# Recurrence of an eight-core attention and mixture kernel: chunks of 64 tokens against chunks of 32, one head per quarter of the array

**Profile.** One profiled execution on the slowest core, in us unless ns is written; L12 is line 12 of the kernel. 1 busy time (PEld: TensorE's weight loads), 2 busy tenths in 40 slices (PEclk: granted clock), 3 DMA queues, 4 the chain that ended last, 5 costly groups with the idle time before them and its releaser, 6 DMA issues.

```text
span 445.9 us, 14850 instructions; the slowest of 8 cores (442.1 to 445.9 us)
## 1 busy us (share of the span) xinstructions
PE 401.8 (90%) x6384; PEld 325.7 (73%) x6384; DVE 299.4 (67%) x604; ACT 216.1 (48%) x517; POOL 175.1 (39%) x223
## 2 busy tenths in 40 slices
PE   7898697989879999999999979997899997999996
PEld 5776466877667778777878767786677886878884
DVE  4568977696757665957694778474983577444476
ACT  1175427835483378346644664465233454325433
POOL 9203441364134423541474256500574215344031
PEclk9999799999899999999999999998999999999999
DMA  5990000000000000000000000000000000000001
GB/s 132 251 295 3 0 27 1 1 4 3 1 1 3 4 1 1 3 3 3 0 4 4 3 1 3 1 2 4 0 3 1 3 1 1 2 3 3 1 14 36
DMA packets 6417, 9.28 MB, mean 21 GB/s; under 512 B 1680, under 2 KB 4432, under 8 KB 6096
## 3 DMA queue, kind: packets, MB, share of 16 engines
q1 hardware_dynamic: 6352, 8.33, 6.7%
HBM read 7.80 MB, written 0.52 MB: 19 GB/s over the span
## 4 chain that ended last, share of the span: by engine, by line
PE 63%; DVE 18%; ACT 12%; issue 6%; POOL 0%; DVEq 0%; POOLq 0%; ACTq 0%
PE ps L546 9%; PE ps L412 6%; PE ps L611 4%; PE ps L433 3%; PE ps L351 3%; PE ps L630 3%; ACT L927 3%; PE ps L306 3%; DVE gm L1588 3%; DVE gm L1592 3%; PE ps L622 3%; PE ps L568 2%; DVE ar L1604 2%; DVE mtmp L1451 2%; PE ps L557 2%
## 5 line engine op out<-in xcount | busy, mean ns | idle before, releaser
L1296 POOL TENSOR_TENSOR bk<-bk,tot 128x256 f32<-128x256 f32 x96 | 93.8, 997 | 146.7 <-PE ps L546 146.7
L928 ACT ACTIVATE gl<-gm 32x128 f32<-32x128 f32 x160 | 49.4, 309 | 84.7 <-DVE gm L1592 55.8
L1604 DVE TENSOR_TENSOR ar<-ar,tot 128x512 f32<-128x512 f32 (+1 forms) x48 | 44.5, 928 | 61.4 <-PE ps L546 60.8
L546 PE MATMUL ps<-ar,bk 128*64 128x64 f32 (+1 forms) x1536 | 67.3, 241 | 9.8 <-DVE gm L1588 4.8
L546 PEld LDWEIGHTS ps<-ar,bk 128*64 128x64 f32 x1536 | 60.2, 140 | 17.0 <-issue 9.4
L1324 POOL TENSOR_TENSOR bk<-kh,rootd 128x512 f32<-128x512 f32 x8 | 10.1, 1268 | 81.6 <-DVE kh L1541 81.6
L412 PE MATMUL ps<-mixt,w_x_B 128*128 128x256 f32 x144 | 36.8, 398 | 5.7 <-ACT mixt L928 5.7
L1451 DVE SCALAR_TENSOR_TENSOR mtmp<-ps,prm,dx 128x256 f32<-128x256 f32 x72 | 30.7, 477 | 13.8 <-PE ps L412 13.2
L412 PEld LDWEIGHTS ps<-mixt,w_x_B 128*128 128x128 f32 x144 | 27.1, 197 | 10.4 <-issue 6.0
L927 ACT ACT_TABLE_LOAD x22 | 28.2, 1283 | 12.8 <-PE ps L457 6.8
L1592 DVE COPY_PREDICATED gm<-c_mask_g,ps 128x512 f32<-128x512 int32 x36 | 32.6, 905 | 0.0
(11 more groups left out here) (183 smaller groups left out, 824.3 us busy)
## 6 DMA issues: line engine op xcount, KB each, us to landing
x_in<-x SPq DMA_DIRECT2D x6, 256.0 KB, 5.9
w_wi<-w_wi_dram SPq DMA_DIRECT2D x1, 1024.0 KB, 8.6
w_wo<-w_wo_dram SPq DMA_DIRECT2D x1, 1024.0 KB, 11.9
x_own<-x SPq DMA_DIRECT2D x2, 256.0 KB, 7.1
w_lora_B<-w_lora_B_dram SPq DMA_DIRECT2D x1, 512.0 KB, 9.7
out<-xmt SPq DMA_DIRECT2D x4, 128.0 KB, 1.8
w_kW<-w_kW_dram SPq DMA_DIRECT2D x1, 256.0 KB, 4.1
w_vW<-w_vW_dram SPq DMA_DIRECT2D x1, 256.0 KB, 5.7
```

Source lines behind the costliest of these rows:

```text
L546: last = mm(dst, bk[:, g, c, j, k, :], rhs, start=True, stop=True)
L928: return nc.scalar.activation(dst, src, f, **scaling)
L1296: tt(v, v, d, ALU.mult).then_inc(S(f"bk{k}_scaled"), 1)
L1604: run(v.tensor_tensor(a, a, tv.unsqueeze(1).unsqueeze(3).to_broadcast([128, 2 * queries, 4 * n, m]), ALU.mult), "ar_scaled")
```

**Starting point.**

| | before |
|---|---|
| time, median of 3 runs | 447.77 us (446.44 to 448.82) |
| profiled execution: its time, and the slowest core's span | 447.71 us, 445.9 us |
| spans of the 8 cores | 442.1 to 445.9 us |
| mean granted TensorE clock of the cores | 0.980 to 0.985 |
| TensorE matmul, busy | 401.8 us, 6384 records |
| VectorE, ScalarE, GpSimd, busy | 299.4, 216.1, 175.1 us |

**Reference program.**

```python
def wkv7(r, w, k, v, a, b):             # 4 heads of 64 channels, S is 64 x 64 per head
    decay = exp(w)
    def step(S, inp):
        rt, dt, kt, vt, at, bt = inp
        sa = einsum('bhij,bhj->bhi', S, at)
        S = S * dt[:, :, None, :] + sa[..., None] * bt[:, :, None, :] + vt[..., None] * kt[:, :, None, :]
        return S, einsum('bhij,bhj->bhi', S, rt)

xn = layernorm(x)
dx = shifted(xn) - xn
mix = tanh((xn + dx * x_miu) @ x_A).reshape(B, T, 6, 32)
miu = lambdas + einsum('btgk,gkc->gbtc', mix, x_B)
r_in, w_in, k_in, v_in, a_in, g_in = xn[None] + dx[None] * miu
v = v_in @ vW.T; r = r_in @ rW.T; g = tanh(g_in @ g_A) @ g_B
w = -softplus(-(w_miu + tanh(w_in @ w_A) @ w_B)) - 0.5
k = normalised(k_in @ kW.T + tanh(k_in @ k_A) @ k_B)
a_gate = sigmoid(a_time + a_in @ a_A @ a_B) * 2
y = wkv7(r, w, k * exp(min(w / 2, 0)), v, -k, k * a_gate)
s = (groupnorm(y) + bonus(r, k, v)) * g @ oW.T
out = x + s * silu(mixture_of_8_low_rank_experts(xn))   # relu hidden of 1024
```

**Patch.** A chunk has 32 tokens instead of 64, so 8 chunks in a tile, 5 gram levels and 4 doublings. Head h gets quarter h of the partitions: grams have queries on the output's partitions, each head's product writes 32 partitions and reads 64 rows; inverse, chain and outputs are 32 wide per head. The zero padding of `ar`, `x_B` and `wk_B` goes, and the two mixes of a pair use different 32-row groups. The order in each step is written anew, with 8 chain links in place of 4, and most `keep_clock` calls with `w["oW"]` are gone. Values, gate, bonus, group norm and the order of the engines' other work follow the new layout. Of the diff, removed lines that stand in the kernel above are mostly left out.

```diff
-STEPS = 64
+STEPS = 32
...
-            def miu(pair, halves=(0, 1)):
+            def miu(pair):
                 if pair == 0:
                     wait(pe, "mixt_done", 1)
                     wait(pe, "v_done", 0)
-                    wait(pe, "bkt_done", 0)
                     wait(pe, "mixf_done", 4)
                 elif pair == 1:
                     wait(pe, "mx_0_done", 2)
...
                     wait(pe, "bonus_done", 0)
                     wait(pe, "gate_done", 0)
                     pe.wait_ge(S("y1_read"), 1)
-                for k in halves:
-                    for c in range(2):
+                for c in range(2):
+                    for k in range(2):
+                        r = slice(X_ROWS[2 * pair + k], X_ROWS[2 * pair + k] + 32)
                         last = mm((OWN_BANKS if pair == 2 else (FA, FB_))[k][:, c * 256:(c + 1) * 256],
-                                  w["x_B"][:, 2 * pair + k, c * 128:(c + 1) * 128], mixt[:, pair // 2, :], start=True, stop=True)
-                    last.then_inc(S("miu_own_mm" if pair == 2 else "miu_mm"), 1)
+                                  w["x_B"][r, 2 * pair + k, c * 128:(c + 1) * 128], mixt[r, pair // 2, :], start=True, stop=True)
+                        if c == 1:
+                            last.then_inc(S("miu_own_mm" if pair == 2 else "miu_mm"), 1)
...
             def wk_B():
                 wait(pe, "hwk_done", 1)
                 wait(pe, "ha_done", 1)
                 for c in range(2):
...
+                    mm(FB_[:, c * 256:(c + 1) * 256], w["wk_B"][0:64, c * 128:(c + 1) * 128], h_wk[0:64, :], start=True, stop=True)
+                    last = mm(FA[:, c * 256:(c + 1) * 256], w["wk_B"][64:128, c * 128:(c + 1) * 128], h_wk[64:128, :],
+                              start=False, stop=True, skip_group_check=True)
                 last.then_inc(S("wk_B_mm"), 1)
...
+                for j in range(J):
+                    tokens = slice(g * L + j * STEPS, g * L + (j + 1) * STEPS)
+                    for k in range(2):
+                        for h in range(H):
+                            last = mm(FA[quarter(h), (g * J + j) * N:(g * J + j + 1) * N], xd[:, xd_slot(V_), k, tokens],
+                                      w["vW"][:, k, h * N:(h + 1) * N], start=(k == 0), stop=(k == 1))
...
             def gram(l, own):
...
+                m, a, step = 1 << l, ar[steps["rec"] % 3], steps["rec"] + 2
                 if l == 0:
                     wait(pe, "ar0_ready", 0)
                     pe.wait_ge(S("xnc_done"), 1 + sum(len(tiles) for s, tiles in LN_STEP.items() if s < step))
                     wait(pe, "bk0_ready", 0)
                     wait(pe, "bk1_ready", 0)
                     wait(pe, "ar1_ready", 0)
...
+                    wait(pe, "bkt_done", 0)
                     wait(pe, "diag_read", 0)
                 else:
                     wait(pe, "ar_scaled", l)
...
+                    wait(pe, "bk_scaled", l)
+                    wait(pe, "g_stored", l)
+                for chunk in range(CHUNKS):
+                    g, j, t = place(chunk)
+                    for q in range(2 if own else 1):
+                        for h in range(H):
+                            dst = GB[quarter(h), q * 256:(q + 1) * 256].rearrange("p (k x n) -> p k x n", k=2, n=HALF)[:, :, chunk, :]
+                            last = mm(packed(dst, m), a[half(h), q, g, h // 2, t], left(bk[half(h), :, g, h // 2, t], m),
+                                      start=True, stop=True)
                 last.then_inc(S("g_mm"), 1)
             def inv_x(l):
...
+                m, u = 1 << l, tinvt[steps["rec"] % 2]
+                if l == 1:
+                    wait(pe, "inv1_done", 1)
+                    wait(pe, "bkt_done", 0)
+                else:
+                    wait(pe, "inv_added", l - 1)
+                wait(pe, "gl_done", l + 1)
+                for x in range(0, G * J, 2):
+                    for h in range(H):
+                        last = mm(CB[quarter(h), x * HALF:(x + 2) * HALF], gl[l % 2][quarter(h), x:x + 2, :],
+                                  right(u[quarter(h), x:x + 2, :], m), start=True, stop=True)
                 last.then_inc(S("x_mm"), 1)
             def inv_off(l):
                 wait(pe, "x_done", l)
                 wait(pe, "turned_done", l)
...
+                for x in range(0, G * J, 2):
+                    for h in range(H):
+                        last = mm(CB[quarter(h), 128 + x * HALF:128 + (x + 2) * HALF], turned[quarter(h), x:x + 2, :],
+                                  xb[quarter(h), x:x + 2, :], start=True, stop=True)
+                last.then_inc(S("off_mm"), 1)
...
+            def keys_to_tokens(g):
+                wait(pe, "bk_scaled", LEVELS)
+                if g == 0:
+                    wait(pe, "g_stored", LEVELS)
+                else:
+                    wait(pe, "inv_added", DOUBLINGS)
+                for j in range(J):
+                    for k in range(2):
+                        for h in range(H):
+                            last = mm(KEY_BANKS[g][quarter(h), (2 * j + k) * N:(2 * j + k + 1) * N],
+                                      bk[half(h), k, g, h // 2, j * STEPS:(j + 1) * STEPS], ident[half(h), half(h)],
                                       start=True, stop=True)
...
                 last.then_inc(S("bkt_mm"), 1)
...
+            def from_state(a, chunk, bank, col):
+                g, j, t = place(chunk)
                 for h in range(H):
...
+                    last = mm(bank[quarter(h), col:col + N], ar[steps["chain"] % 3][half(h), a, g, h // 2, t],
+                              state[half(h), h // 2, :], start=True, stop=False, skip_group_check=True)
                 return last
             def chain_p(chunk):
...
+                g, j, t = place(chunk)
+                if chunk == 0:
+                    wait(pe, "inv_added", 0)
+                    wait(pe, "rows_turned", 0)
                 wait(pe, "state_done", chunk)
...
+                from_state(0, chunk, CH, 0)
                 for h in range(H):
...
+                    last = mm(CH[quarter(h), 0:N], gt[steps["chain"] % 2][quarter(h), 0, chunk, :], zv[steps["chain"] % 3][quarter(h), g, j, :],
+                              start=False, stop=True, skip_group_check=True)
                 last.then_inc(S("p_mm"), 1)
             def chain_sa(chunk):
...
                 wait(pe, "p_done", chunk + 1)
                 for h in range(H):
...
+                    last = mm(CH[quarter(h), N:2 * N], tinvt[steps["chain"] % 2][quarter(h), chunk, :], pp[quarter(h), :],
+                              start=True, stop=True)
                 last.then_inc(S("sa_mm"), 1)
...
+            def y_before(chunk):
+                g, j, t = place(chunk)
                 if steps["chain_own"]:
                     pe.wait_ge(S("y_done"), G * (steps["chain_own"] - 1) + g + 1)
...
+                elif chunk == 0:
                     wait(pe, "gate_done", 0)
                     wait(pe, "bonus_done", 0)
...
+                from_state(1, chunk, Y_BANKS[g], j * N)
+                for h in range(H):
+                    mm(Y_BANKS[g][quarter(h), j * N:(j + 1) * N], gt[steps["chain"] % 2][quarter(h), 2, chunk, :],
+                       zv[steps["chain"] % 3][quarter(h), g, j, :], start=False, stop=False, skip_group_check=True)
+            def y_after(chunk):
+                g, j, t = place(chunk)
                 wait(pe, "sa_done", chunk + 1)
                 for h in range(H):
...
+                    last = mm(Y_BANKS[g][quarter(h), j * N:(j + 1) * N], gt[steps["chain"] % 2][quarter(h), 1, chunk, :],
+                              zs[quarter(h), g, j, :], start=False, stop=True, skip_group_check=True)
                 last.then_inc(S("y_mm"), 1)
             def chain_inc(chunk):
...
+                g, j, t = place(chunk)
+                if chunk % J == 0:
+                    wait(pe, "bkt_done", (g - 1))
                 wait(pe, "sa_done", chunk + 1)
...
+                for k, z in ((1, zv[steps["chain"] % 3]), (0, zs)):
+                    for h in range(H):
+                        last = mm(ps[half(h), 2 + h // 2, INC:INC + N], bkt[steps["chain"] % 2][quarter(h), g, j, k, :],
+                                  z[quarter(h), g, j, :], start=(k == 1), stop=(k == 0), skip_group_check=True)
                 last.then_inc(S("inc_mm"), 1)
...
@@ the order of TensorE in one step; the removed order stands in the kernel above @@
+                last_products(step)
+                experts(base, 0)
+                sa(0)
+                of_rec(gram, 0, own_r_)
+                inc(0)
+                of_front(mix, own_f)
+                p(1)
+                of_rec(gram, 1, own_r_)
+                sa(1)
+                experts(base, 1)
+                inc(1)
+                of_front(miu, 0)
+                p(2)
+                of_rec(gram, 2, own_r_)
+                sa(2)
+                of_rec(inv_x, 1)
```

(176 more changed lines are left out.)

861 lines of the change are left out of this document (302 added, 559 removed).

**Effect.** Run time went up by 4.2%.

| | before | after |
|---|---|---|
| time, median of 4 runs | 447.16 us (446.44 to 448.82) | 466.47 us (464.11 to 469.47) |
| ratio, 95% interval | 1 | 1.0421 (1.0368 to 1.0474) |
| mean granted clock of the 8 cores | 0.980 to 0.985 | 0.870 to 0.912 |
| time at the lower clock level, by core | 13 to 18 us | 79 to 121 us |
| TensorE busy, idle (slowest core) | 401.8, 44.1 us | 387.5, 77.3 us |

The account below looks back on a forecast made before the run. TensorE was taken to bound the kernel, busy 401.8 of 445.9 us. 306 us of its work, 44 idle as before, 28 more idle and 10 for the clock gave 388 us, range 354 to 428 in 8 cases of 10.

Parts of the forecast that it names:

- Clock: more gaps and no holding products, 10 us.: Whole kernel: the granted clock, already down to 0.92 in one stretch before, falls further and adds 10 us.
- The removed holding products: Products with w_oW that only hold the clock: taking them out saves TensorE 14 us; their absence counts toward 10 us of clock.
- Chain and outputs: 2900 records at 18 ns, 54 us: 36 less.: Recurrence chain and outputs on TensorE: about 91 us before, in five groups of 1144 records, 54 us after.
- The row that gave 18 ns: Earlier measurement at L501: 64 columns, both row halves and both column halves in turn, 2.3 us for 128 records.
- The mixes: Products at L412, 36.7 us on TensorE: running two row groups at once halves them, 18 us less.
- Grams: Gram products on TensorE: 67 us before; after, 5 levels, 3200 records at 15 ns, 48 us: 19 less.
- The keys: Keys to tokens on TensorE: they become 1024 short records and cost 8 us more.
- the relief of VectorE and ScalarE: VectorE and ScalarE: each loses about 50 us of work, and neither takes over as the bound.
- Idle time: TensorE's gaps: 44 us before, plus 25 to 30 us from 64 chain links instead of 32, each with three hand-overs.
- The strongest way to slower: Sparse, small products put the clock at its lower level some 40% of the time: 120 us more, near 470; slower 0.12.

**Why the prediction was wrong.**

The prediction was 388 us; measured were 466.47, slower by 4.2%. The main cause is the granted clock: half speed for 79 to 121 us of each core's span (mean 110), against 13 to 18 before (mean 15). On the slowest core, 100 of TensorE's 387.5 busy us ran at half clock, so the same work at full clock would take 337 us. The sum reads 337 of work, 50 from the clock and 77 idle, together 464.8; the prediction had 306, 10 and 72. Of the 77 us missed, 40 are the clock, 31 the work and 5 the idle time.

What the clock cost in span may be less than these 50 us, as TensorE may otherwise have waited more. At the slope of 0.34 us of span for 1 us at half clock that the eight cores show, the 95 us more cost about 32 us. At the clock of before the changed kernel would take about 426 us where the profiled cores of before take 444, both means of eight cores. That is an estimate which carries the line far beyond the 79 to 121 us it was drawn from; by it the rewrite gains some 18 us, and the clock takes them back and 14 more.

- "Clock: more gaps and no holding products, 10 us." This step failed. It looked for what makes the clock fall, and not for how long it then stays down. Gaps do stand before the falls: in the 4 us before each of the 101 falls of the changed kernel TensorE was idle for 0.7 to 3.2 us. But then TensorE worked for 14.00 of 14.00 us at a clock of 0.51. The form of the products decides a good part of that length: with the mixes on 128 rows again, the same place of the step was back at full clock after 3.4 to 6.8 us in place of 13.7 to 17.1. Holding products put back on 128 rows brought 462.3 us and a clock near 0.90; the same calls at the same places on 32 rows 475.0 us and 0.875. And in the kernel before, the mixes moved to 32-row groups alone, with less array time, cost 1.9%. The clock records of the profiled executions, means of eight cores:

| kernel | stretches at half clock | length of one, us | half clock in all, us |
|---|---|---|---|
| before | 3.8 | 4.0 | 15 |
| before, without holding products | 7.1 | 4.8 | 34 |
| before, mixes on 32 rows | 7.8 | 5.8 | 45 |
| changed | 12.6 | 8.7 | 110 |
| changed, mixes on 128 rows | 12.0 | 6.8 | 81 |
| changed, holding products on 128 rows | 11.6 | 7.7 | 90 |
| changed, holding products on 32 rows | 12.1 | 9.7 | 117 |

  In the changed kernel the rows of these products change how long a stretch lasts, and hardly how many there are; in the kernel before, either part of the change taken alone about doubled the number. The number of stretches went from 3.8 to 12.6 with the rewrite. The Trainium skill, page "TensorE: Matmul & The Clock Gate", section "What's actually happening", ties the two levels to how busy TensorE has been recently. The two levels and the idle time before the falls agree with this trace; the busy time alone does not settle which level is granted, as the holding products on 32 and on 128 rows show, and there the measurement decides.
- The removed holding products were rightly named, and are the small part: without them the kernel before takes 451.06 us, 4 more.
- "Chain and outputs: 2900 records at 18 ns, 54 us: 36 less." This term was mis-sized too. (2900 at 18 ns are 52 us and not 54, which changes little.) The records are 2928. Counted from each record's start to the start of TensorE's next one, they hold TensorE for 91 us, of which the half clock made 9: 82 at full clock, against 78 before. The gain of 36 us was a loss of 4. Groups that follow each other at full clock, from the last step:

```profile
440.40 0.31 PE L598 MATMUL ps<-pp,tinvt 32*32 32x64 f32 x8
440.64 0.32 PE L579 MATMUL ps<-state,ar 64*32 64x64 f32 x8
440.89 0.31 PE L611 MATMUL ps<-zv,gt 32*32 32x64 f32 x8
441.06 0.31 PE L618 MATMUL ps<-zs,gt 32*32 32x64 f32 x8
441.30 0.34 PE L629 MATMUL ps<-zv,bkt 32*64 32x64 f32 x8
441.46 0.30 PE L629 MATMUL ps<-zs,bkt 32*64 32x64 f32 x8
```

  Eight records of one kind take 0.17 us when the next group has the same tile form (L611 to L618, L629 to L629), and 0.24 to 0.25 us when the form changes (L598, L579, L618); behind the second L629 a change takes 0.22 to 0.23. The row that gave 18 ns was a long run of one form. Four changes and one plain start in each of 64 links, and the outputs, come to the 82 us. The Trainium skill, page "TensorEngine Tiling (Array Packing)", section "Key Properties", says that a change of tiling mode, not just of tile, drains the engine; by that, the trace agrees, with 0.06 to 0.08 us for each change.
- The mixes: half the array time was nearly right at full clock (1.13 us for eight records of 256 columns, 1.89 before), but they ran at half clock, 2.08 us, for more than half of their time, and took 27.1 us in all in place of 18.
- Grams were forecast at 15 ns a record and took 13; from start to start and at full clock they fell from 62 us to 31, 13 more than forecast, which made up for a part of the chain. The keys (20.6 us against 18) and the relief of VectorE and ScalarE were near the forecast. Idle time rose by 33 us, forecast 28.
- The last step, from the last copy of the keys to the end, was not priced. It grew from 31 us to 45 to 50 on all cores; with no time at half clock it would be near 40, by a line through the eight cores. Four more links stand there with little to fill them and part of the experts' work moved into it; which of the two made it longer was not tested. In the steady steps, with the clock full in both kernels, a tile takes 38.2 to 39.1 us in place of 41.6 to 42.5, and the one before it 39.7 to 40.9 in place of 42.2 to 42.4.
- The strongest way to slower was the right one: half clock for 40% of the time and 470 us. It was 24% (110 of 458 us) and 466. That 470 lies so near is luck: its sum adds 120 us for the clock where the trace shows 50, and leaves out both the added idle time and the dearer chain. It was given a chance of 0.12.

What stays open: why the half clock comes so much more often, 12.6 times a core in place of 3.8. The small forms of grams and chain and the gaps at the hand-overs came with the same rewrite, and only the mixes, the second products of decay and key, and the holding products were varied in form.

**What to carry to other kernels.**

A product cut into 32-row groups saves array time and can lose the clock; before it is cut, look at what else runs near it, and count the stretch at half clock as well as at full. After an idle stretch, ask which products will run next: here those on 128 rows brought the clock back sooner. Price a burst of small products by the burst (here 0.17 us for eight records, 0.25 with a change of form), not by the mean of a long run, and from start to start, since the busy times of short groups overlap. If products are put in only to hold the clock, give them all 128 rows; those on 32 rows cost their time and held nothing here.

**What the runs showed of the hardware.**

- TensorE was busy for 14.00 of 14.00 us with a granted clock of 0.51, right after 4 us in which it was busy for 1.76. Of these 14 us, 11.0 were products on 32 and 64 rows.
- With the mixes on 128 rows the stretch at half clock at that place lasted 3.4 to 6.8 us on the eight cores, with the mixes on 32 rows 13.7 to 17.1.
- 28 products of 256 columns with 128 rows moved the mean clock from 0.88 to 0.90 and the time by -4 us; with 32 rows by nothing and some +8.5 us.
- Eight records of 64 columns spread over four quarters of the array are followed by the next group after 0.25 us; eight on 64 rows and 64 columns in the kernel before after 0.61:

```profile
174.76 0.67 PE L630 MATMUL ps<-pp,tinvT 64*64 64x64 f32 x8
175.37 1.99 PE L351 MATMUL ps<-xnc_own,w_wi 128*128 128x256 f32 x8
```

- In the run with both the mixes on 128 rows and the holding products put back, two cores of one die show a third level, 0.81, for 135 us. There a record of the mixes takes 437 ns, against 379 on another core. The Trainium skill, page "TensorE: Matmul & The Clock Gate", section "Seeing it yourself", has a warning on a peak-current limit that takes a die to 13/16 of the clock; 0.8125 in these records is that ratio, though here it showed on two cores of the four only.
